# Attention and int8 layer kernel: the first batch's stages up to its stacks written out ahead of the slots, the weight of the second layer quantised inside them

## The chip, the cores and the metric

The kernel runs on one core of a Trainium2 chip. The metric is the device time of one launch in microseconds (us), lower is better. Besides TensorE (PE), VectorE (DVE), ScalarE (ACT) and GpSimd (POOL), which compute, the sync engine (SP) issues most of the transfers; ACT issues some as well. PSUM, where TensorE writes, has eight banks of 128 partitions x 512 fp32 numbers.

## What is computed

Sixteen batches of 512 tokens x 256 features go through a normalised attention with 16 heads of 16 features, and then through a normalised product in int8 arithmetic. Cut to what matters:

```python
x  = L0_attn_x                                  # (16, 512, 256), fp32
n1 = (x - mean(x)) / sqrt(var(x) + 1e-5)
q, k, v = (split_heads(n1 @ w + b) for w, b in ((wq, bq), (wk, bk), (wv, bv)))
q, k = rope(q, k)                               # x1*cos - x2*sin, x1*sin + x2*cos
attn = softmax(einsum("bhqd,bhkd->bhqk", q, k) * 16 ** -0.5)
x  = x + merge_heads(attn @ v) @ wo + bo
n2 = (x - mean(x)) / sqrt(var(x) + 1e-5)
ls = max(absmax(n2, axis=2), 1e-12) / 127       # one scale a token
rs = max(absmax(rhs, axis=0), 1e-12) / 127      # one scale a column of the 256x256 rhs
acc = int8(round(n2 / ls)) @ int8(round(rhs / rs))
out = x + acc * ls * rs
```

## The kernel before

**Slots.** The program is a list of slots, from -37 on. In a slot each engine does a fixed sequence of small pieces, one head of one batch being the measure: four transposed score products (`scoresT`, L864), two pairs of row score products (`scores`, L879), four exponentials (L567), two row maxima (L697), and, in between, at three positions A, C and E of the slot, one "unit" of projection work. Batch b runs 16 slots behind batch b-1, so most slots work on three batches. The numbers at the top of the file say at which slot of its batch a stage stands: the load of x at -37, its statistics at -34, the normalisation on POOL at -27, the units `xT` (transposes) at -24, `q` and `k` from -21 on, `v` from -12 on, the row maxima from -7 on, and head 0 at slot 0.

**The one shared bank.** All units (`xT`, `q`, `k`, `v`, `maxT`, `wo`, `xqT`, `ffn`) write into one PSUM bank, `shared`. `unit` on PE waits until the unit before it has been moved out (`shared_free`), and the mover (ACT or DVE) waits for `shared_full`. `q` and `k` are done in four units of 128x256 each. The other banks are two for `scoresT`, four for `scores` and one for `y_acc`.

**From q and k to the stacks.** ACT moves the units into `qk` and adds the bias (L543). POOL does the rope (L497 to L504, six instructions for q and six for k). Then q and k are each split into three bf16 parts: ACT rounds (L581), POOL subtracts (L459), ACT rounds again, POOL subtracts again. SP copies the parts into `q_stack` and `k_stack` (L385), 24 transfers of 128 KB for one batch. The first row score product of a batch waits for all 24 (`stack_loaded`).

**The rhs.** At slot -12, ahead of that slot's own work, `turn_rhs` on PE and `quantise_rhs` on DVE turn `rhs`, take its column maxima, scale and round it, and turn it back, all of it through `shared`, step by step: PE L801, DVE L631 to L645, PE L807, DVE L647, PE L811, DVE L649. PE waits there until DVE is done with the last step; the `v` units of batch 0 stand behind it.

**Order.** Each engine runs its list strictly in the order written. Batch 0's stages stand in the slots -37 to -8, where there are no scores of another batch beside them.

## Time and profile before

| | us |
|---|---|
| median of three runs (1162.59 to 1165.58) | 1165.26 |
| the profiled execution, its device time | 1165.82 |
| the profiled execution, its span in the trace | 1163.8 |

| engine | busy, us | share of the span |
|---|---|---|
| TensorE | 1057.3 | 91% |
| VectorE | 837.5 | 72% |
| ScalarE | 765.7 | 66% |
| GpSimd | 633.7 | 54% |

The profiled execution is 0.56 us above the median, and 2.0 us of it lie outside the span. The table of 40 slices of 29 us each shows TensorE at 4, 4 and 8 tenths in the first three, at 9 or more from the fourth to the 37th, and at 7, 3 and 2 in the last three. The chain of work that ended last goes through TensorE for 76% of the span, VectorE for 11% and ScalarE for 5%.

### The profile page before, as it was taken

What the parts mean: (1) busy time and instruction counts of PE and PEld (TensorE: products, weight loads), DVE (VectorE), ACT (ScalarE), POOL (GpSimd) and SP (SyncE); (2) the same over time, 40 slices, a digit from 0 to 9 for tenths busy, and PEclk for the clock granted to TensorE, in tenths of its full rate; (3) what the DMA queues carried; (4) which work ended last, traced back from release to release, by engine and by line L of the source; (5) the groups of instructions that cost most, each with busy time, mean ns of one, the idle gap of its engine ahead of it and who ended that gap; (6) DMA issues with size and microseconds to landing.
All of it is one profiled execution on the core that took longest, in us unless ns stands there. A gap on an engine that the chain in (4) does not pass through costs nothing.

```text
span 1163.8 us, 16530 instructions
## 1 busy us (share of the span) xinstructions
PE 1057.3 (91%) x5578; PEld 446.4 (38%) x5578; DVE 837.5 (72%) x1143; ACT 765.7 (66%) x1474; POOL 633.7 (54%) x681
## 2 busy tenths in 40 slices
PE   4488999999999999999999999999999999999732
PEld 2242434444444444444344444444444444423211
DVE  2457677877878787887878777778878787788332
ACT  1216787767777777767777777777677777777600
POOL 3726262757567564657576575646575665521243
PEclk9998999999999999999999999999999999999965
DMA  3302124232334333342424343332424242320220
GB/s 110 103 24 95 34 83 102 68 99 66 114 71 128 75 107 89 89 111 54 110 57 124 74 125 79 101 93 77 93 71 117 60 129 57 115 70 21 57 64 18
DMA packets 95381, 97.09 MB, mean 83 GB/s; under 512 B 15554, under 2 KB 90946, under 8 KB 95298
## 3 DMA queue, kind: packets, MB, share of 16 engines
q1 hardware_dynamic: 93346, 94.47, 29.7%
q10 hardware_dynamic: 1952, 1.58, 0.5%
q8 instruction: 44, 0.72, 0.3%
q14 instruction: 39, 0.32, 0.1%
HBM read 27.27 MB, written 8.91 MB: 31 GB/s over the span
## 4 chain that ended last, share of the span: by engine, by line
PE 76%; DVE 11%; ACT 5%; issue 4%; POOL 2%; DMA 1%; POOLq 0%; SPq 0%; ACTq 0%; DVEq 0%
PE y_acc L897 19%; PE scoresT L864 17%; PE scores L879 15%; PE shared L850 13%; PE shared L841 10%; DVE rowmax L697 5%; ACT probs L567 4%; DVE f_amax L762 1%; DVE f L679 1%; PE shared L824 1%; PE shared L834 1%; ACT xqT L551 1%; DVE y_recip L750 1%; PE shared L828 1%; DMA yT<-recips 0%
## 5 line engine op out<-in xcount | busy, mean ns | idle before, releaser
L697 DVE TENSOR_REDUCE rowmax<-scores 128x2 f32<-128x1024 f32 x512 | 618.6, 1219 | 146.5 <-PE scores L879 144.6
L567 ACT ACTIVATE probs<-scoresT 128x512 f32<-128x512 f32 x1024 | 597.9, 601 | 171.2 <-PE scoresT L864 157.8
L864 PE MATMUL scoresT<-q_stack,k_stack 98*128 98x512 bf16 x1024 | 387.7, 383 | 18.6 <-ACT probs L567 14.4
L879 PE MATMUL scores<-k_stack,q_stack 96*128 96x512 bf16 x1024 | 308.6, 383 | 2.9 <-DVE rowmax L697 2.7
L897 PE MATMUL y_acc<-probs,v_ones 128*17 128x512 f32 x2048 | 270.3, 600 | 1.7 <-ACT y_quad L596 1.7
L864 PEld LDWEIGHTS scoresT<-q_stack,k_stack 98*128 98x128 bf16 x1024 | 97.7, 97 | 238.1 <-ACT probs L567 171.9
L879 PEld LDWEIGHTS scores<-k_stack,q_stack 96*128 96x128 bf16 x1024 | 100.7, 99 | 100.3 <-DVE rowmax L697 7.7
L543 ACT ACTIVATE qk<-shared,bqk 128x256 f32<-128x256 f32 x128 | 61.0, 477 | 73.6 <-PE shared L841 73.6
L497 POOL TENSOR_TENSOR parts<-qk,cos_sb 128x512 f32<-128x512 f32 x32 | 47.9, 1496 | 97.4 <-ACT qk L543 97.4
L459 POOL TENSOR_TENSOR parts<-qk,parts 128x1024 bf16<-128x1024 f32 x32 | 68.2, 2132 | 52.5 <-ACT parts L581 52.5
L500 POOL TENSOR_TENSOR parts<-qk,sin_sb 128x512 f32<-128x512 f32 x32 | 41.0, 1281 | 102.4 <-ACT qk L543 102.4
L486 POOL TENSOR_TENSOR f<-x,f 128x1024 f32<-128x1024 f32 x15 | 35.4, 2362 | 109.9 <-DVE f L679 109.9
L581 ACT CAST parts<-qk 128x512 bf16<-128x512 f32 x128 | 78.5, 617 | 13.9 <-POOL qk L504 12.0
L850 PE MATMUL shared<-wo_sb,yT 128*128 128x256 f32 x256 | 73.2, 410 | 6.8 <-DVE yT L755 4.6
L841 PE MATMUL shared<-xnT,wq_sb 128*128 128x256 f32 x256 | 73.4, 412 | 2.7 <-ACT qk L543 1.8
L850 PE MATMUL shared<-wv_sb,xnT 128*128 128x256 f32 x256 | 73.3, 411 | 2.1 <-DVE v_ones L669 1.6
L841 PE MATMUL shared<-xnT,wk_sb 128*128 128x256 f32 x256 | 71.5, 403 | 2.9 <-ACT qk L543 2.3
L897 PEld LDWEIGHTS y_acc<-probs,v_ones 128*17 128x17 f32 x2048 | 34.0, 95 | 104.4 <-issue 89.3
L459 POOL TENSOR_TENSOR qk<-qk,parts 128x1024 f32<-128x1024 f32 x32 | 67.7, 2139 | 0.0
L472 POOL TENSOR_SCALAR f<-f,f_inv 128x256 f32<-128x256 f32 x60 | 27.7, 480 | 63.7 <-DVE f_inv L766 63.7
L850 PEld LDWEIGHTS shared<-wo_sb,yT 128*128 128x128 f32 x256 | 47.5, 197 | 37.6 <-issue 17.8
L841 PEld LDWEIGHTS shared<-xnT,wq_sb 128*128 128x128 f32 x256 | 48.8, 202 | 29.1 <-ACT qk L543 11.1
(80 smaller groups left out, 900.7 us busy)
## 6 DMA issues: line engine op xcount, KB each, us to landing
q_stack<-parts SPq DMA_DIRECT2D x192, 128.0 KB
k_stack<-parts SPq DMA_DIRECT2D x192, 128.0 KB
xn<-in_L_attn_x_dram SPq DMA_DIRECT2D x17, 512.0 KB, 8.0
y_raw<-y_quad SPq DMA_DIRECT2D x128, 64.0 KB
yT<-recips SPq DMA_DIRECT2D x32, 256.0 KB
x<-in_L_attn_x_dram SPq DMA_DIRECT2D x15, 512.0 KB, 4.2
out_dram<-f SPq DMA_DIRECT2D x15, 512.0 KB, 5.2
q_stack<-maxparts SPq DMA_DIRECT2D x128, 4.0 KB, 1.7
```

The lines of the kernel that those rows point to most:

```text
L459: nc.gpsimd.tensor_tensor(rest, whole, parts[:, which, n], ALU.subtract).then_inc(rest_done, 1)
L497: nc.gpsimd.tensor_tensor(rope[:, which, 0, :], first, cos_sb[:, :], ALU.mult)
L500: nc.gpsimd.tensor_tensor(rope[:, which, 1, :], second, sin_sb[:, :], ALU.mult)
L543: nc.scalar.activation(qk[:, half, which, tokens], shared[:, 0:T // 2], ACT.Identity, bias=bqk[:, half, which:which + 1]).then_inc(shared_ ...
L567: nc.scalar.activation(probs[:, h % 8, kt, :], scoresT[kt % 2][:, :], ACT.Exp, scale=SCALE).then_inc(exp_done, 1)
L581: last = nc.scalar.copy(parts[:, which, n, half], qk[:, half, which, :])
L697: nc.vector.tensor_reduce(rowmax[:, g % 2, col:col + 2], scores[pair][:, :, :], AX.X, ALU.max).then_inc(rowmax_done, 1)
L841: last = nc.tensor.matmul(shared[:, 0:T // 2], w[:, k, half, :], xnT[:, k, tokens], start=(k == 0), stop=(k == KT - 1))
L850: last = nc.tensor.matmul(shared[:, u * D:(u + 1) * D], rows[:, k, t * P:(t + 1) * P], weights[:, k, :], start=(k == 0), stop=(k == KT - 1))
L864: nc.tensor.matmul(scoresT[kt % 2][:, :], k_stack[:, parity(b), h, kt * P:(kt + 1) * P], q_stack[:, parity(b), h, :], start=True, stop=Tru ...
L879: last = nc.tensor.matmul(scores[pair][:, u, :], q_stack[0:ROWS, parity(b), h, qt * P:(qt + 1) * P], k_stack[0:ROWS, parity(b), h, :], sta ...
L897: last = nc.tensor.matmul(y_acc[LANE * j:LANE * j + VW, :], v_ones[:, parity(b), kt, h, :], probs[:, h % 8, kt, :], start=(kt == 0), stop= ...
```

## The change

Batch 0 no longer has the stages `xT`, `q`, `k`, `v`, their normalisation, rope, splitting and stack copies in the slots. Each engine does its share of them in a piece written out ahead of the first slot, which is now -21:

- x of batch 0 comes in four transfers of 128 KB, first in SP's queue; the weights wq and wk and the rope tables now stand in ACT's queue, and rhs, wo and bo are issued by ACT after its first copy.
- Normalisation: the statistics stay on DVE and follow the four transfers; DVE and no longer POOL applies scale and shift, before it the weights are permuted; POOL works out scale and shift.
- Transposes go to the two `scoresT` banks, q and k to the four `scores` banks in units of 128x512, v to the `scoresT` banks again. PE waits for no mover between q, k and v.
- DVE moves q and k out of PSUM, adds the bias and multiplies by cos or sin in one instruction (`scalar_tensor_tensor`), then subtracts and adds. ACT rounds. POOL subtracts for q, DVE for k. SP issues 18 of the 24 stack transfers and ACT six.
- x of batch 1 is asked for when batch 0's transposes are done; the stages of batch 1 and all later ones stay where they were in the slots.
- The rhs becomes three more units of batch 0: `("rhs", 0)` at slot 1 E, `("rhs", 1)` at slot 3 E, `("rhs", 2)` at slot 9 C. The instructions are the same. Its scratch space moves out of `probs` into `f` and `x2`.

The diff, cut to its core:

```diff
+RHS_UNITS = [("rhs", 0, 1, E), ("rhs", 1, 3, E), ("rhs", 2, 9, C)]
+FIRST, END = LOAD_X + 16, 16 * (B - 1) + STORE + 1
...
@@ sync
-            for n, w in enumerate((wq, wk)):
-                sp.dma_start(w_raw[:, n], w.rearrange("(k p) n -> p k n", p=P)).then_inc(weights_loaded, 16)
+            for n in range(TT):
+                sp.dma_start(xn[:, n, :], x_tok[0][:, n, :]).then_inc(first_x[n], 16)
...
+            sp.wait_ge(first_xT, 2)
+            sp.dma_start(xn[:, :, :], x_tok[1]).then_inc(x_loaded, 16)
+            sp.wait_ge(first_rounded, 1)
+            put_parts(0, 0, 0)
+            sp.wait_ge(first_rounded, 2)
+            put_parts(0, 0, 1)
+            sp.wait_ge(first_rounded, 3)
+            put_parts(0, 1, 0)
+            sp.wait_ge(first_rest_q, 2)
+            put_parts(0, 0, 2)
@@ gpsimd
+            scale_and_shift(0, ln1_stats, mv1, ln1, ln1_rstd)
+            q_whole = qk[:, :, 0, :]
+            pool.wait_ge(first_rounded, 1)
+            nc.gpsimd.tensor_tensor(q_whole, q_whole, parts[:, 0, 0], ALU.subtract).then_inc(first_rest_q, 1)
+            pool.wait_ge(first_rounded, 2)
+            nc.gpsimd.tensor_tensor(parts[:, 0, 2], q_whole, parts[:, 0, 1], ALU.subtract).then_inc(first_rest_q, 1)
@@ scalar
+            act.wait_ge(first_xT, 1)
+            nc.scalar.copy(xnT[:, 0, :], scoresT[0][:, :]).then_inc(first_xnT_act, 1)
...
+            act.wait_ge(first_rope, 1)
+            take_first(0, 0)
+            act.wait_ge(first_rest_q, 1)
+            take_first(0, 1)
+            act.wait_ge(first_rope, 2)
+            take_first(1, 0)
+            act.wait_ge(first_rest_k, 1)
+            take_first(1, 1)
+            act.wait_ge(first_rounded, 4)
+            put_first_k(1)
+            act.wait_ge(first_rest_k, 2)
+            put_first_k(2)
@@ vector
+            dve.wait_ge(ln1_rstd, 4)
+            for n in range(TT):
+                nc.vector.tensor_scalar(xn[:, n, :], xn[:, n, :], ln1[:, 1, n:n + 1], ln1[:, 3, n:n + 1],
+                                        ALU.mult, ALU.add).then_inc(first_ln, 1)
...
+                        last = nc.vector.scalar_tensor_tensor(
+                            out=target, in0=scores[which][:, half, :], scalar=bqk[:, half, which:which + 1],
+                            in1=table[:, :], op0=ALU.add, op1=ALU.mult)
...
+            rope_first(0)
+            rope_first(1)
+            dve.wait_ge(bias_loaded, BIAS_LOADS)
+            move_first_v(0)
+            move_first_v(1)
+            k_whole = qk[:, :, 1, :]
+            dve.wait_ge(first_rounded, 3)
+            nc.vector.tensor_tensor(k_whole, k_whole, parts[:, 1, 0], ALU.subtract).then_inc(first_rest_k, 1)
+            move_first_v(2)
+            move_first_v(3)
+            dve.wait_ge(first_rounded, 4)
+            nc.vector.tensor_tensor(parts[:, 1, 2], k_whole, parts[:, 1, 1], ALU.subtract).then_inc(first_rest_k, 1)
@@ tensor
-            pe.wait_ge(wperm_made, 1)
...
+            for which, w in enumerate((wq_sb, wk_sb)):
+                for half in range(2):
+                    for k in range(KT):
+                        if which == half == 0 and k == 1:
+                            pe.wait_ge(first_xnT_dve, 1)
+                        last = nc.tensor.matmul(scores[which][:, half, :], w[:, k, half, :], xnT[:, k, :],
+                                                start=(k == 0), stop=(k == KT - 1))
+                    last.then_inc(first_units, 1)
```

TensorE at the start of the program. Before, down to the first row scores (`scores` from the stacks):

```order
L828 MATMUL shared<-ident,xn 128x128 x8
L841 MATMUL shared<-xnT,wq_sb 128x256 x8
L841 MATMUL shared<-xnT,wk_sb 128x256 x8
L801 MATMUL shared<-ident,probs 128x128 x4
L807 MATMUL shared<-ident,probs 128x128 x4
L811 MATMUL shared<-probs 128x256
L850 MATMUL shared<-wv_sb,xnT 128x256 x8
L828 MATMUL shared<-ident,xn 128x128 x8
L879 MATMUL scores<-k_stack,q_stack 128x512 x10
```

And now, in the same stretch:

```order
L828 MATMUL scoresT<-ident,xn 128x128 x8
L838 MATMUL scores<-xnT,wq_sb 128x512 x4
L838 MATMUL scores<-xnT,wk_sb 128x512 x4
L844 MATMUL scoresT<-wv_sb,xnT 128x256 x8
L862 MATMUL shared<-ident,xn 128x128 x8
L932 MATMUL scores<-k_stack,q_stack 128x512 x10
```

The three rhs steps (L801, L807, L811) are gone from between k and v, and what follows v, batch 1's transposes and the row scores, is the same.

VectorE behind the second `maxT` unit (slot 1, which is PE's `maxT` of heads 4 to 7). Before:

```order
L662 SCALAR_TENSOR_TENSOR maxparts<-shared,maxparts 16x128
L697 TENSOR_REDUCE rowmax<-scores 128x2 x7
L669 TENSOR_TENSOR v_ones<-shared,bv_all 128x16x16
L697 TENSOR_REDUCE rowmax<-scores 128x2
```

And now (`f` and `x` here are rhsT and the scratch in `x2`):

```order
L700 SCALAR_TENSOR_TENSOR maxparts<-shared,maxparts 16x128
L734 TENSOR_REDUCE rowmax<-scores 128x2
L669 COPY f<-shared 128x512
L671 TENSOR_REDUCE x<-f 128x2
L673 TENSOR_SCALAR x<-x 128x2
L675 RECIPROCAL x<-x 128x2
L678 TENSOR_SCALAR f<-f,x 128x256
L679 TENSOR_SCALAR x<-ident,x 128x128
...
L682 TENSOR_SCALAR f<-f 128x512
L734 TENSOR_REDUCE rowmax<-scores 128x2 x4
L684 CAST rhs_q<-shared 128x512
L734 TENSOR_REDUCE rowmax<-scores 128x2 x2
```

Nine instructions (L678 and L679 each stand there twice) now lie between the second row maximum of slot 1 and the first of slot 2.

## Rows read from the trace of the kernel before

**Rows 1.** Windows: start and end, busy us (instructions) per engine, PEclk, DMA share, GB/s

```profile
0.00:20.00 20.00, 4.85 (x14) 3.12 (x15) 4.66 (x21) 3.14 (x5) 4.92 (x17) 1.00 0.58 161
40.00:60.00 20.00, 6.41 (x14) 3.57 (x14) 13.06 (x11) 3.41 (x6) 15.14 (x15) 1.00 0.36 118
200.00:264.00 64.00, 62.91 (x348) 27.10 (x340) 52.18 (x72) 47.18 (x92) 39.58 (x42) 1.00 0.31 82
```

**Rows 2.** Chain that ended last, in order of time: start us, us, what

```profile
1.72 4.71 DMA xn<-in_L_attn_x_dram
6.53 1.42 DVE bn L710 x4
...
10.76 2.18 POOL xn L444 x4
...
16.72 2.06 PE shared L841 x4
...
37.88 1.13 PE shared L801 x4
...
55.34 2.09 PE shared L850 x4
...
65.78 1.13 PE shared L828 x4
...
68.68 0.87 PE scores L879 x2
```

**Rows 3.** Timeline of VectorE in the rhs stage: start us, us, what

```profile
39.03 0.69 DVE L631 COPY probs<-shared 128x512 f32<-128x512 f32 x1 [17.44 <-PE shared L801]
...
40.48 1.27 DVE L635 TENSOR_SCALAR probs<-probs 128x2 f32<-128x2 f32 x1
...
49.41 2.24 DVE L645 TENSOR_SCALAR probs<-probs 128x512 f32<-128x512 f32 x1
```

**Rows 4.** Timeline of GpSimd beside it

```profile
42.91 4.25 POOL L459 TENSOR_TENSOR qk<-qk,parts 128x1024 f32<-128x1024 f32 x2
```

**Rows 5.** Groups by line and shape, whole run: count, busy us, mean ns, idle before

```profile
L669 DVE TENSOR_TENSOR v_ones<-shared,bv_all 128x256 f32<-128x256 f32 x64 | 27.0, 422 | 27.5 <-PE shared L850 27.5
```

**Rows 6.** Groups by line and shape, from 0 to 140 us

```profile
L581 ACT CAST parts<-qk 128x512 bf16<-128x512 f32 x16 | 9.4, 614 | 9.3 <-POOL qk L504 7.4 <-POOL qk L459 1.9
L459 POOL TENSOR_TENSOR parts<-qk,parts 128x1024 bf16<-128x1024 f32 x4 | 8.5, 2135 | 2.2 <-ACT parts L581 2.2
```

**Rows 7.** One line's instructions: shortest/median/longest ns, first and last start

```profile
L755 DVE TENSOR_TENSOR yT<-y_raw,yT x16: 1215/1215/2529, 198.6 to 1128.3; 128x1024 f32<-128x1024 f32 x16
```

**Rows 8.** Timeline of SP's queue: stack copies of batch 0

```profile
33.60 3.88 SPq L385 DMA_DIRECT2D q_stack<-parts  x6
...
54.91 1.47 SPq L385 DMA_DIRECT2D k_stack<-parts  x2
```

**Rows 9.** Windows, as rows 1, while SP issues stack copies without a break

```profile
52.00:56.00 4.00, 2.70 (x8) 1.49 (x7) 1.12 (x2) 0.00 (x0) 3.39 (x7) 1.00 0.54 185
```

**Rows 10.** Timeline of TensorE: a 128x256 unit, then slots 2 and 3

```profile
80.85 1.13 PE L841 MATMUL shared<-xnT,wq_sb 128*128 128x256 f32 x4
...
97.59 0.38 PE L864 MATMUL scoresT<-q_stack,k_stack 98*128 98x512 bf16 x1
100.50 0.39 PE L864 MATMUL scoresT<-q_stack,k_stack 98*128 98x512 bf16 x1 [2.53 <-ACT probs L567]
100.73 0.60 PE L879 MATMUL scores<-k_stack,q_stack 96*128 96x512 bf16 x2
```

**Rows 11.** Timeline of VectorE in slots 1 to 3

```profile
95.69 3.46 DVE L697 TENSOR_REDUCE rowmax<-scores 128x2 f32<-128x1024 f32 x3
101.36 1.23 DVE L697 TENSOR_REDUCE rowmax<-scores 128x2 f32<-128x1024 f32 x1 [2.21 <-PE scores L879]
```

**Rows 12.** Timeline of GpSimd in slots 1 to 3

```profile
98.04 1.26 POOL L504 TENSOR_TENSOR qk<-parts,qk 128x512 f32<-128x512 f32 x1
99.26 4.21 POOL L459 TENSOR_TENSOR qk<-qk,parts 128x1024 f32<-128x1024 f32 x2
104.12 2.12 POOL L459 TENSOR_TENSOR parts<-qk,parts 128x1024 bf16<-128x1024 f32 x1 [0.65 <-ACT parts L581]
```

**Rows 13.** Windows of one microsecond, as rows 1

```profile
98.00:99.00 1.00, 0.00 (x0) 0.00 (x0) 1.00 (x2) 0.00 (x0) 1.00 (x2) 1.00 0.35 89
103.00:104.00 1.00, 0.54 (x2) 0.14 (x2) 1.00 (x1) 1.00 (x4) 0.47 (x1) 0.50 0.53 172
109.00:110.00 1.00, 1.00 (x5) 0.86 (x4) 0.00 (x0) 0.60 (x1) 0.91 (x2) 0.73 0.55 192
```

More of the change, by code:

```diff
@@ L65 @@
 FINAL_ADD, STORE = 43, 44
-BIAS_SLOT = -23
-RHS_SLOT = -12
+AHEAD = ("xT", "q", "k", "v")
 A, C, E = range(3)
@@ L177, in quad_step, with filled, batch_at, batch_after_first @@
+UNIT_AT = unit_table()
+ORDER = {UNIT_AT[key]: count for count, key in enumerate(sorted(UNIT_AT))}
+def filled(name, n, b):
+    return ORDER[name, n, b] + 1 if (name, n, b) in ORDER else 0
+def batch_at(slot, offset):
+    return next((b for b in range(B) if place(b, offset) == slot), None)
+def batch_after_first(slot, offset):
+    b = batch_at(slot, offset)
+    return None if b == 0 else b
+def wait(eng, sem, value):
+    if value > 0:
+        eng.wait_ge(sem, value)
 def quad_step(slot):
@@ L331, in _, with put_parts @@
         def _(sp):
[L333 to L349 removed]
+            def put_parts(b, which, part):
+                stack = (q_stack, k_stack)[which]
+                for g, pair in enumerate(GROUPS):
+                    if pair[which] != part:
+                        continue
+                    for half in range(2):
+                        sp.dma_start(stack[2 * g + half:ROWS:ROWS // HALF, b % 2],
+                                     parts[:, which, part, half, :]).then_inc(stack_loaded, 16)
@@ L350, in slot @@
+            put_parts(0, 0, 0)
[5 more added lines that the diff above has]
+            put_parts(0, 0, 2)
+            def slot(s):
+                b = batch_after_first(s, LOAD_X)
+                if b is not None and b > 1:
+                    source = x_tok[b]
+                    wait(sp, shared_full, filled("xT", KT - 1, b - 1))
                     sp.dma_start(xn[:, :, :], source).then_inc(x_loaded, 16)
@@ L369, in slot @@
                 for part in range(3):
-                    for which, stack in enumerate((q_stack, k_stack)):
-                        b = batch_at(s, r, STACK[part][which])
+                    for which in range(2):
+                        b = batch_after_first(s, STACK[part][which])
                         if b is None:
@@ L416, in slot @@
                     sp.dma_start(target, ffn_rows(b)[:, :, :]).then_inc(stored, 16)
-            slots(sp, slot)
+            for s in range(FIRST, END):
+                slot(s)
             sp.wait_ge(stored, 16 * B)
@@ L785, in _, with slot @@
-            slots(dve, slot)
+            def slot(s):
+                row_maxima(s, 0)
+                unit(s, A)
+                ln1_sums_of(s, 0)
+                row_maxima(s, 1)
+                unit(s, C)
+                normalise_y(s)
+                ln1_sums_of(s, 1)
+                quant_scale(s)
+                unit(s, E)
+                ln2_reuse(s)
+                ln2_sums_of(s)
+            for s in range(FIRST, END):
+                slot(s)
         @block.tensor
@@ L817, in unit @@
+            for n in range(TT):
+                for k in range(KT):
+                    last = nc.tensor.matmul(scoresT[n // 2][:, n % 2 * D:(n % 2 + 1) * D], xnT[:, k, n * P:(n + 1) * P],
+                                            wv_sb[:, k, :], start=(k == 0), stop=(k == KT - 1))
+                last.then_inc(first_units, 1)
+            pe.wait_ge(stack_ones, 16)
+            def unit(s, pos):
+                found = UNIT_AT.get((s, pos))
                 if found is None:
```

593 lines of the change are left out of this document (291 added, 302 removed).

## The prediction

> **What bounds the kernel now.** I read the windows first. A batch takes 64 us in the steady part, and TensorE is busy for 62.91 of them [rows 1]: nothing that other engines do faster there can move the end. The change leaves that part alone, so what it is worth must be read ahead of it. There TensorE is busy for 4.85 of the first 20 us and for 6.41 of the 20 us from 40 on [rows 1]. Second, the chain: it shows what those stretches wait for. x lands at 6.43 (1.72 + 4.71), statistics and normalisation last until 12.94, the units of q and k run from 16.72 to 37.8, the rhs from 37.88 to 55.3, v from 55.34 to 65.7, batch 1's transposes from 65.78, and the first row scores on the chain come at 68.68 [rows 2]. From there on the lists of the engines are the same in both kernels, but for the three rhs units. So the question is in two parts: when do the row scores start, and what do the rhs units cost where they stand now.
>
> **The start, step by step.** All times are those of the span.
> x: the four pieces and wq, wk are together the 1 MB that was in flight before; I keep 6.4 for the last piece. Its statistics are a quarter of 1.42, and from the end of all four to the normalisation took 10.76 - 7.95 = 2.8 [rows 2], which holds the aggregation and POOL's four small operations: 6.4 + 0.4 + 2.8 = 9.6. The permutation of the weights (1.6 us on DVE) lies under POOL's operations.
> Normalisation on DVE: four times 256 columns. No such row is there; the nearest, an addition of 256 columns out of PSUM, takes 0.42 [rows 5], which makes 1.7 at the upper end; at the lower end I put half of that, as an estimate. I take 1.0: 10.6. The last pair of transposes is half of 1.13, and a copy of 512 columns on DVE is 0.69 [rows 3]: q starts at 11.8, where it was 16.72.
> q and k: the columns are as many as before, 2.06 for four times 256 [rows 2], but PE no longer waits for a mover between units: four units of 2.1 are done at 13.9, 16.0, 18.1 and 20.2.
> Rope on DVE: four operations out of PSUM at 0.69 each, of which two can be done only after the second unit, then two of 512 columns from SBUF at half of 1.215 [rows 7]: q at 16.0 + 1.4 + 1.2 = 18.6. ACT rounds q (two times 0.61, [rows 6]): 19.8. POOL subtracts, 2.14 [rows 6]: 21.9. k is in PSUM at 20.2, its products end at 21.6, its two sums at 22.8 to 23.1. ACT rounds q again until 23.1, then k until 24.3. POOL's second subtraction runs from 23.1 to 25.2, DVE's first one for k, 1.2 us, from 24.3 or from 25.2 on, say until 26.4. ACT until 27.6, DVE until 28.8.
> Then DVE does the statistics of batch 1, 1.42 + 0.4: 30.6. POOL's small operations 2.3 and its normalisation 2.18: 35.1. Batch 1's transposes and the first row scores follow as before, 68.68 - 65.78 = 2.9 [rows 2]. **The row scores stand at 38.0 in place of 68.7: 30.7 us gained.** v is hidden: it runs on PE from 20.2 to 24.4.
>
> **What is hidden beside it.** The 24 stack copies: SP issues six in 3.88 us [rows 8], 0.65 each, so its 18 take from 19.8 to 31.5; ACT's six stand between 27.6 and 31.5. Before, one queue moved 185 GB/s at a DMA share of 0.54 [rows 9]; by share, two queues may reach some 340 GB/s against 400 asked, which is under 1 us late. With 2 to 3 us to landing they are in at 34.5, 3.5 us before they are needed. If that cover goes, the loss starts there. x of batch 1 is asked for at 11.1 and not needed before 28.8.
>
> **A rule against the change.** DVE subtracts for k now while POOL subtracts for q. The one DVE operation with two SBUF inputs in the trace takes 1215 ns in at least half of 16 cases and 2529 in the longest [rows 7], so most of its cases meet nothing, and one seems to have waited. The Trainium skill, page "SBUF — State Buffer", section "Who interferes with whom", says that such an instruction contends with a GpSimd one that reads SBUF and that the second of the two waits for the other to end. By that rule k's subtraction starts at 25.2, as I have it; without it at 24.3, and the rows would stand 0.9 us earlier.
>
> **The rhs in the slots.** What it was: from 39.03 to 51.65 on DVE, 12.6 us [rows 3], for work that is about 3 us if nothing stands in its way (two operations of 0.69, and seven short ones). The rest is waiting for GpSimd: the fixed 128x2 operation took 1.27 us, the 128x512 one 2.24 [rows 3], while POOL ran its instructions of 2.12 without a gap [rows 4]; one DVE operation gets in at each end of a POOL instruction.
> Where it is now: DVE ends slot 1's row maxima at 96.9 on the clock of before (the first of three at 95.69, [rows 11]). Copy and maximum: 98.4. The 128x2 operation waits for POOL's L504 to end at 99.3 [rows 12]. The next waits for the first L459, until 101.4, the next for the second, until 103.5. Then POOL has nothing: its next piece, at 104.12 [rows 12], needs ACT's rounding in slot 3, ACT needs a transposed score that stands behind slot 3's row scores on PE, and those wait for DVE's row maxima of slot 2. So the last four run freely in some 1.1 us: 104.6. Row maximum, 1.22: PE gets on at 105.8, where it did so at 100.73 [rows 10], a place where it had already waited 2.5 us for ACT. **Cost: 5.1 us.** Bounds: without POOL in the way the chain ends at 100, and slot 3's row scores go at 101.3, cost about 1; if every operation waits as before it ends at 109.5, cost 10. Queued behind DVE's chain are the row maxima of slot 2, behind them PE's scores, behind those ACT's exponentials.
> PE's own part: four transposes twice and one product, 1.13 + 1.13 + 1.2 at the slow rate, less than half of that each at the fast one. The first set lies in the wait; the others cost **1.3** (0.9 to 2.3), since TensorE is the bound from slot 4 on. The two late moves on DVE (0.69 and 0.42) lie under PE.
>
> **The clock.** In the first 78 us four 128x256 products take 2.06, at 80.85 they take 1.13 [rows 2, 10], the column for the clock reading 1.00 in both. Later it is plain: after a gap of 2.53 us on PE (98 to 100.5) the granted clock falls from 1.00 to 0.50, the 2.4 and 1.2 GHz levels, reads 0.50 from 103 on and is back between 109 and 110 [rows 13], with PE busy in between. That stretch is paid for today. With the rhs there, PE stands still for about 4 us instead of 2.5, so the slow stretch starts about as early and ends about 3 us later. At half rate that is **1.5** (0 to 4).
>
> **Sum.** -30.7 + 5.1 + 1.3 + 1.5 = -22.8. Against the profiled execution, 1165.8 - 22.8 = 1143.0; against the median it would be 1142.5. A difference of 0.3%, 3.5 us, is about what can be told from no change here.
>
> **The rivals.**
> 1. The rhs costs next to nothing in the slots: POOL's instructions leave gaps, cost 1 for DVE, no longer slow clock: -30.7 + 1 + 1.3 = -28.4, 1137.4. For it: DVE is idle for 2.2 us at that place anyway [rows 11]. Against it: POOL runs L504 and twice L459 back to back just there [rows 12]. 13%.
> 2. The rhs costs as much as before, 10, and the clock 4: -30.7 + 10 + 2.3 + 4 = -14.4, 1151.4. For it: before, each of six operations waited. Against it: POOL's own work hangs on the stalled engines. 12%.
> 3. The stacks are late, not batch 1's normalisation. 3.15 MB at 185 GB/s [rows 9], if two queues give no more than one, are 17 us from 19.8: 36.9, plus 2.5 to landing, 39.4, and further if the parts come late: 1.5 to 4 us worse, 1144.5 to 1147. 10%.
> 4. Slower: the chain on DVE. It is the one new thing in the path of all engines. It decides the sign only when it holds PE for over 30 us, that is if nine operations waited for more than 3 us each, longer than the longest POOL instruction beside them [rows 4]. 1%.
> 5. The start is not shortened, because something I count as hidden takes the place of the rhs and of the waits (the bias and rope loads behind the weights in ACT's queue): it would have to be 25 us late, while DMA is at a share of 0.58 in the first 20 us [rows 1]. 2%.
>
> **How the numbers follow.** My forecast, 1138.5 to 1148, has 62%. With rivals 1 to 3 it is 97%. The bounds of the single terms give 1135 (rows 1.5 earlier, cost 1) to 1152. I leave out the outer halves of rivals 1 and 2: **1136 to 1151**. Faster by over 0.3%: 97%; within 0.3%: 2%; slower: 1%.
>
> **What would show it.** The first row scores at 38 (36 to 40), after POOL's normalisation of batch 1 and not after a DMA. In the DVE timeline behind the second row maximum of slot 1, nine operations over 7.7 us, three of them with lengths that end with a POOL instruction. A gap of about 4 us on PE ahead of slot 3's row scores, and a stretch at clock 0.50 a little longer than 6.6 us. From slot 10 on every row 23 us earlier than before. I am wrong if the row scores wait for the stacks, if the chain on DVE takes 3 or 12 us, or if the steady part no longer takes 64 us a batch.

## The result, and the profile after

| | before | after |
|---|---|---|
| median of the runs, us | 1164.99 | 1147.00 |
| lowest to highest of the four runs of after | | 1144.69 to 1148.35 |
| profiled execution's own time | 1165.8 | 1148.35 |
| its span | 1163.8 | 1146.3 |

The ratio of the times is 0.9847, with a 95% interval from 0.9826 to 0.9869: 18.0 us faster by the medians, 17.5 by the spans. Run again beside the last experiments, the same kernel gave 1146.07 against 1165.46, ratio 0.983 (0.9817 to 0.9843).

> The changed kernel itself, unaltered, beside the others of this call, as their base. 1146 to 1148, as before.

The steady part is as it was. Windows of after (start and end, busy us and instructions of PE, PEld, DVE, ACT and POOL, granted clock, DMA share, GB/s); they answer to the last of [rows 1] and to [rows 9]:

```profile
200.00:264.00 64.00, 62.90 (x348) 26.78 (x347) 50.63 (x70) 47.27 (x92) 39.58 (x42) 1.00 0.35 92
...
28.00:40.00 12.00, 1.15 (x6) 0.67 (x4) 7.92 (x16) 3.41 (x6) 4.96 (x8) 0.66 0.53 177
```

TensorE is busy for 62.90 of 64 us, as before. So nearly everything stands ahead of it, and the timeline of TensorE shows when the row scores (L932) start:

```profile
15.53 6.73 PE L838 MATMUL scores<-xnT,wq_sb 128*128 128x512 f32 x8 [0.56 <-ACT xnT L482]
22.10 3.60 PE L838 MATMUL scores<-xnT,wk_sb 128*128 128x512 f32 x8
25.53 3.62 PE L844 MATMUL scoresT<-wv_sb,xnT 128*128 128x256 f32 x16
41.49 1.09 PE L862 MATMUL shared<-ident,xn 128*128 128x128 f32 x4 [12.35 <-POOL xn L392]
...
47.36 1.89 PE L932 MATMUL scores<-k_stack,q_stack 96*128 96x512 bf16 x4 [2.93 <-DMA q_stack<-parts]
...
78.56 0.39 PE L917 MATMUL scoresT<-q_stack,k_stack 98*128 98x512 bf16 x1 [2.09 <-ACT probs L554]
83.76 1.03 PE L932 MATMUL scores<-k_stack,q_stack 96*128 96x512 bf16 x2 [4.81 <-DVE rowmax L734]
```

The same timeline of before has:

```profile
68.47 1.91 PE L879 MATMUL scores<-k_stack,q_stack 96*128 96x512 bf16 x4
```

Three differences make up the result. The row scores start at 47.36, where they started at 68.47: **21.1 us earlier**. From there to slot 3's row scores it takes 83.76 - 47.36 = 36.4, where it took 100.73 - 68.47 = 32.3 [rows 10]: **4.1 given back**. That leaves 17.0, and the lead is still 17.0 near the end, where VectorE takes a maximum at 1098.61 (L799) that it took at 1115.60 (L762) before. Another 0.5 comes in the last 50 us, which the change does not touch; what it is isn't located.

The 4.1 are themselves a sum. From the transposed score product ahead of the wait to slot 3's row scores it takes 83.76 - 78.56 = 5.2, where it took 100.73 - 100.50 = 0.2 [rows 10]: the wait on VectorE costs 5.0. Up to that product 0.8 was won (31.2 from the first row scores, where it was 32.0). TensorE was back at its fast rate sooner: the second 128x256 unit behind the first row scores takes 1.25 us here and 1.99 before. It takes 1.07 in the repeat of this kernel and 1.99 in the run with the first rhs unit moved, so this part comes and goes.

The first item is 9.4 us late against the predicted 38.0, in two pieces. Batch 1's transposes stand at 41.49 and not at 35.1: 6.4. And the row scores wait 2.93 us more, for a stack copy. The start also varies from one kernel to the next without a change to it: the repeat of after and four of the runs below have the same program up to the first stack copy, and in the six traces the products of q start at 14.38 to 15.53 and take 4.94 to 6.57, and the first copy is issued at 23.46 to 26.23. This trace is the latest of the six, so up to 2.8 of the 6.4 are not there each time. The chain that ended last, in order of time, shows one of the first steps and the copies (start, us, what):

```profile
9.51 1.27 POOL ln L379
...
34.92 0.94 SPq L272
...
38.59 1.30 SPq L272
...
39.94 7.38 DMA q_stack<-parts
```

The chain runs over SP's issues (L272) to a copy of q. An issue takes 0.94 to 1.30 there while ACT issues beside it, and the last copy is 7.38 us on its way. ACT's six issues take 6.84, 1.14 each; before, SP's took 0.65 [rows 8]. The window 28:40 above gives the reason: DMA share 0.53 and 177 GB/s with two queues at work, where one queue had 0.54 and 185 [rows 9]. Two queues moved no more than one.

The second item, on VectorE's timeline in slot 1. The chain behind the second row maximum, from 74.87 until the next one can start at 82.49:

```profile
74.87 0.67 DVE L669 COPY f<-shared 128x512 f32<-128x512 f32 x1
...
76.29 1.09 DVE L673 TENSOR_SCALAR x<-x 128x2 f32<-128x2 f32 x1
...
77.62 1.97 DVE L678 TENSOR_SCALAR f<-f,x 128x256 f32<-128x256 f32 x1
79.51 2.14 DVE L679 TENSOR_SCALAR x<-ident,x 128x128 f32<-128x128 f32 x1
81.57 0.34 DVE L678 TENSOR_SCALAR f<-f,x 128x256 f32<-128x256 f32 x1
81.83 0.28 DVE L679 TENSOR_SCALAR x<-ident,x 128x128 f32<-128x128 f32 x1
82.15 0.43 DVE L682 TENSOR_SCALAR f<-f 128x512 f32<-128x512 f32 x1
82.49 3.57 DVE L734 TENSOR_REDUCE rowmax<-scores 128x2 f32<-128x1024 f32 x3
```

GpSimd beside it:

```profile
76.10 1.25 POOL L458 TENSOR_TENSOR qk<-parts,qk 128x512 f32<-128x512 f32 x1
77.32 4.24 POOL L414 TENSOR_TENSOR qk<-qk,parts 128x1024 f32<-128x1024 f32 x2
```

L678 and L679 stand there twice each, once with GpSimd at work (1.97, 2.14) and once with GpSimd idle (0.34, 0.28). The long ones end as GpSimd's instructions end (77.35, near 79.45, 81.56).

### The profile page after: what moved, and what is told of

The parts are those of the page before. It is cut to its first block, busy times and chain, and to the rows that moved or that the text cites. A ratio compares the mean times of both kernels' runs of the same rounds, so it can differ in the third digit from the quotient of the medians.

```text
span 1146.3 us, 16323 instructions
## 1 busy us (share of the span) xinstructions
PE 1043.1 (91%) x5562; PEld 438.8 (38%) x5562; DVE 846.7 (74%) x1162; ACT 761.7 (66%) x1465; POOL 612.6 (53%) x663
## 3 DMA queue, kind: packets, MB, share of 16 engines
q10 hardware_dynamic: 3312, 2.89, 0.8%
## 4 chain that ended last, share of the span: by engine, by line
PE 75%; DVE 11%; ACT 5%; issue 4%; DMA 2%; POOL 2%; SPq 1%; POOLq 0%; ACTq 0%; DVEq 0%
PE y_acc L950 19%; PE scoresT L917 17%; PE scores L932 15%; PE shared L901 12%; PE shared L892 8%; DVE rowmax L734 5%; ACT probs L554 3%; DVE f_amax L799 2%; DVE f L717 1%; PE shared L858 1%; PE shared L885 1%; SPq L272 1%; ACT xqT L538 1%; DVE y_recip L787 1%; DMA q_stack<-parts 1%
## 5 line engine op out<-in xcount | busy, mean ns | idle before, releaser
L917 PE MATMUL scoresT<-q_stack,k_stack 98*128 98x512 bf16 x1024 | 387.7, 383 | 17.5 <-ACT probs L554 13.3
L932 PE MATMUL scores<-k_stack,q_stack 96*128 96x512 bf16 x1024 | 308.9, 383 | 10.6 <-DVE rowmax L734 7.4
L932 PEld LDWEIGHTS scores<-k_stack,q_stack 96*128 96x128 bf16 x1024 | 100.6, 99 | 109.0 <-DVE rowmax L734 12.8
L530 ACT ACTIVATE qk<-shared,bqk 128x256 f32<-128x256 f32 x120 | 57.2, 477 | 59.6 <-PE shared L892 59.6
L414 POOL TENSOR_TENSOR parts<-qk,parts 128x1024 bf16<-128x1024 f32 x30 | 63.9, 2131 | 58.6 <-ACT parts L568 58.6
L454 POOL TENSOR_TENSOR parts<-qk,sin_sb 128x512 f32<-128x512 f32 x30 | 38.5, 1283 | 97.1 <-ACT qk L530 97.1
L451 POOL TENSOR_TENSOR parts<-qk,cos_sb 128x512 f32<-128x512 f32 x30 | 45.3, 1509 | 79.7 <-ACT qk L530 79.7
L568 ACT CAST parts<-qk 128x512 bf16<-128x512 f32 x120 | 73.9, 617 | 6.3 <-POOL qk L458 6.3
L901 PE MATMUL shared<-wv_sb,xnT 128*128 128x256 f32 x240 | 64.7, 392 | 0.0
L892 PE MATMUL shared<-xnT,wq_sb 128*128 128x256 f32 x240 | 64.4, 390 | 0.3
L892 PE MATMUL shared<-xnT,wk_sb 128*128 128x256 f32 x240 | 63.2, 385 | 0.7 <-DVE maxparts L700 0.7
L414 POOL TENSOR_TENSOR qk<-qk,parts 128x1024 f32<-128x1024 f32 x30 | 63.4, 2136 | 0.0
L892 PEld LDWEIGHTS shared<-xnT,wq_sb 128*128 128x128 f32 x240 | 43.7, 193 | 23.3 <-DVE f L717 10.2
```

Of the source, the lines that this page charges most:

```text
L414: nc.gpsimd.tensor_tensor(rest, whole, parts[:, which, n], ALU.subtract).then_inc(rest_done, 1)
L451: nc.gpsimd.tensor_tensor(rope[:, which, 0, :], first, cos_sb[:, :], ALU.mult)
L454: nc.gpsimd.tensor_tensor(rope[:, which, 1, :], second, sin_sb[:, :], ALU.mult)
L530: nc.scalar.activation(qk[:, half, which, tokens], shared[:, 0:T // 2], ACT.Identity, bias=bqk[:, half, which:which + 1]).then_inc(shared_ ...
L568: last = nc.scalar.copy(parts[:, which, n, half], qk[:, half, which, :])
L892: last = nc.tensor.matmul(shared[:, 0:T // 2], w[:, k, half, :], xnT[:, k, tokens], start=(k == 0), stop=(k == KT - 1))
```

## The experiments

Three theories on the missing part of the gain, and one on what was given back:

- **A**: the chain of batch 0 is 6.4 late because of its own first steps (landing of x, the waits ahead of the normalisation, the products of q).
- **B**: the row scores then wait for the stacks, and these are bound by the DMA engines, not by the queues that issue them. Rival: by the issuing, or by k's subtractions.
- **C**: the 4.1 given back is the rhs chain on VectorE, prolonged by GpSimd. Rival: it belongs to the new start (clock, banks) and would be there without it.

### The rhs chain: before with the rhs in the slots only

The kernel before, with the three rhs units where after has them. The code ahead of the slots is otherwise that of before.

```diff
+RHS_UNITS = [("rhs", 0, 1, E), ("rhs", 1, 3, E), ("rhs", 2, 9, C)]
...
-    found = sorted((place(b, slot), pos, name, n, b) for b in range(B) for name, n, slot, pos in UNITS)
+    found = sorted((place(b, slot), pos, name, n, b) for b in range(B) for name, n, slot, pos in UNITS + (RHS_UNITS if b == 0 else []))
```

> The kernel before with one part of the change alone: the three rhs units in slots 1, 3 and 9, everything else in the old order. Theory: v follows k on PE at 37.9, but the row scores then wait for batch 1's normalisation on GpSimd, which ends at 55.8, and for the last stack copy, about 59. Row scores at 59 in place of 68.5, less 4 us for the chain in slot 1: about 5.5 us faster than before, 1159.5. If the 17.4 us that the rhs took ahead of v were all on the path: 13 us faster, 1152.

Measured: 1162.17 (1161.2 to 1163.15), ratio 0.997 (0.9958 to 0.9981). Timeline of TensorE, then of VectorE:

```profile
56.38 1.08 PE L812 MATMUL shared<-ident,xn 128*128 128x128 f32 x4 [8.09 <-POOL xn L449]
...
59.78 1.89 PE L880 MATMUL scores<-k_stack,q_stack 96*128 96x512 bf16 x4 [0.52 <-DMA k_stack<-parts]
```

```profile
92.38 2.14 DVE L647 TENSOR_SCALAR x<-ident,x 128x128 f32<-128x128 f32 x1
```

The row scores start 8.7 us earlier than before (68.47), and slot 3's start at 96.63, 36.85 later, against 32.3: 4.6 are given back by the same chain with the same lengths. That leaves 4.1 at slot 3; the median says 3.1, where 5.5 had been expected. **Moving the rhs alone is worth 3 us, not the 12 to 17 it took where it stood**: when it goes, batch 1's normalisation on GpSimd is late next (8.09 of idle TensorE in the first row above), and what is left is half eaten in slot 1.

### The rhs chain: its place alone

The changed kernel with one number changed: the first rhs unit stands in slot -12, where TensorE and VectorE have nothing to do.

```diff
-RHS_UNITS = [("rhs", 0, 1, E), ("rhs", 1, 3, E), ("rhs", 2, 9, C)]
+RHS_UNITS = [("rhs", 0, -12, E), ("rhs", 1, 3, E), ("rhs", 2, 9, C)]
```

> The changed kernel with the first rhs unit moved from slot 1 to slot -12, that is behind batch 1's statistics on DVE, while PE waits for batch 1's normalisation and then for the stack copies. Theory A (the DVE chain of 7.6 us in slot 1 holds row maxima, and with them PE for 4.8 us ahead of slot 3): the gap on PE there shrinks to the 2.5 us it had before the change, and the kernel is 4 to 5 us faster than the changed one, 1142 to 1143. Rival B (the gap only takes the place of waits that come later anyway, since ACT and GpSimd are late with batch 1's parts): within 1.5 us of the changed kernel.

Measured: 1141.07 (1140.55 to 1142.54), ratio 0.9789 (0.9776 to 0.9802). VectorE, operations of the chain that were long in slot 1 (the last of the nine starts at 38.23):

```profile
35.37 0.66 DVE L669 COPY f<-shared 128x512 f32<-128x512 f32 x1
...
36.78 0.18 DVE L673 TENSOR_SCALAR x<-x 128x2 f32<-128x2 f32 x1
...
37.19 0.35 DVE L678 TENSOR_SCALAR f<-f,x 128x256 f32<-128x256 f32 x1
```

And TensorE ahead of slot 3:

```profile
46.69 1.89 PE L932 MATMUL scores<-k_stack,q_stack 96*128 96x512 bf16 x4 [3.29 <-DMA q_stack<-parts]
...
78.63 0.61 PE L917 MATMUL scoresT<-q_stack,k_stack 98*128 98x512 bf16 x1 [2.54 <-ACT probs L554]
79.03 1.06 PE L932 MATMUL scores<-k_stack,q_stack 96*128 96x512 bf16 x2
```

The chain takes 3.4 us in place of 7.6, L673 takes 0.18 in place of 1.09, and from the first row scores to slot 3's it is 32.34, the 32.3 of before to a tenth. The wait on VectorE is gone and the one on ACT (2.54) is back at its old length [rows 10]. Theory C holds, and its rival falls: the new start costs the slots nothing. The median is 5.9 below after's, and 0.7 of that is the earlier start of the row scores (46.69), which lies within what the start varies by. GpSimd is not idle beside the moved chain: it runs small operations of 0.20 to 1.02 us and then batch 1's normalisation. What is missing there are the instructions of 2.1 us each.

### All three rhs units into the wait for the stacks

```diff
-RHS_UNITS = [("rhs", 0, 1, E), ("rhs", 1, 3, E), ("rhs", 2, 9, C)]
+RHS_UNITS = [("rhs", 0, -12, E), ("rhs", 1, -8, C), ("rhs", 2, -7, C)]
```

> As rhs_early, and the second rhs unit between batch 1's two transposes (slot -8), the third in slot -7. PE has 2.9 us of waiting for the last stack copies there, and the two units take some 3.5 us with their moves. Theory A: the row scores start at 47.4 to 48.5, the two units no longer cost PE 1 us in slots 3 and 9, so within 1 us of rhs_early. If the units in slots 3 and 9 cost the 1.3 us of the prediction, it is 0.5 to 1 us faster than rhs_early; if they cost nothing there, up to 1 us slower.

Measured: 1139.66 (1138.23 to 1142.51), ratio 0.9782 (0.9765 to 0.9798). The second unit (L876) lies between the two pairs of transposes, and the wait for the stacks shrinks to 0.60:

```profile
41.10 1.12 PE L876 MATMUL shared<-ident,f 128*128 128x128 f32 x4 [0.74 <-ACT xnT L524]
...
44.72 1.89 PE L932 MATMUL scores<-k_stack,q_stack 96*128 96x512 bf16 x4 [0.60 <-DMA q_stack<-parts]
```

The row scores start 2.7 us before the earliest time that was expected, and the units are not the reason: the first stack copy was issued at 23.46 in this trace, the earliest of the six, and from there to the row scores it is 21.3 us.

The intervals of this run and the one before it overlap: the last two units are worth 1.4 us by the medians, which these runs can't tell from nothing.

### The copies: one queue for all

```diff
+            sp.wait_ge(first_rounded, 4)
+            put_parts(0, 1, 1)
+            sp.wait_ge(first_rest_k, 2)
+            put_parts(0, 1, 2)
...
-            act.wait_ge(first_rounded, 4)
-            put_first_k(1)
-            put_first_k(2)
```

> The changed kernel with all 24 stack copies of batch 0 in SP's queue. Theory C (the copies are bound by what the DMA engines do with them, 185 GB/s at a share of 0.54 whichever queue issues them): 24 copies of 128 KB take 17 us at least, the last one lands at 45 to 47.5 as now, and the time is within 1.5 us of the changed kernel. Rival D (a queue is bound by its issue, 0.65 us a copy, and two queues add up): the last copy lands some 3 us later than with two queues, 50, and the kernel is 3 us slower.

Measured: 1148.38 (1147.6 to 1150.93), ratio 0.9857 (0.9843 to 0.9871). SP's queue, the row scores, and the window from 28 to 40:

```profile
25.21 6.52 SPq L272 DMA_DIRECT2D q_stack<-parts  x10
...
37.32 3.86 SPq L272 DMA_DIRECT2D k_stack<-parts  x6
```

```profile
48.69 1.89 PE L933 MATMUL scores<-k_stack,q_stack 96*128 96x512 bf16 x4 [5.24 <-DMA k_stack<-parts]
```

```profile
28.00:40.00 12.00, 0.12 (x1) 0.00 (x0) 6.89 (x15) 2.84 (x6) 5.57 (x9) 0.61 0.54 179
```

One queue moves 179 GB/s, two move 177. And the last copy does not wait to be issued: all 24 issues are done at 41.18 (37.32 + 3.86), 7.5 us before the row scores start. Still, from the first issue to the row scores it is 23.5 us with one queue and 47.36 - 26.23 = 21.1 with two, so the row scores come between what theory and rival had expected. The second queue is worth 2.4 there, not a half; where these 2.4 arise isn't located. In the time it is 1.4 by the medians, and the intervals overlap: the chain happened to be 1.0 earlier in this run.

### The copies: k's subtractions on GpSimd

Both subtractions of k go from VectorE to GpSimd, behind those of q.

```diff
-            nc.vector.tensor_tensor(k_whole, k_whole, parts[:, 1, 0], ALU.subtract).then_inc(first_rest_k, 1)
+            nc.gpsimd.tensor_tensor(k_whole, k_whole, parts[:, 1, 0], ALU.subtract).then_inc(first_rest_k, 1)
```

> The changed kernel with k's two subtractions for batch 0 on GpSimd, behind q's, as they were before the change. Theory C (the row scores start when the stack copies have landed, and these are bound by the 185 GB/s from their first one at 26 us on): k's third part comes some 2 us later, but the copies queue anyway; the row scores stay within 1 us of 47.4 and the time within 1.5 us of the changed kernel. Rival (the chain through k's subtraction and batch 1's normalisation sets the start, as the prediction had it): 1.8 us later and slower.

Measured: 1146.08 (1145.17 to 1147.88), ratio 0.9835 (0.9822 to 0.9848), no difference from after. First issue at 24.14, row scores at 45.04, which is 20.9 (that both are 2 us earlier than in after is the variation of the start). The values of k come later in the chain and nothing is lost: the wait is for the copies' own time.

```profile
45.04 1.46 PE L932 MATMUL scores<-k_stack,q_stack 96*128 96x512 bf16 x3 [2.60 <-DMA k_stack<-parts]
```

### The first steps: loads and weights rearranged

The rope tables and the biases of q and k go to SP's queue behind x, and ACT, not VectorE, permutes the weights. ACT issues the loads of wv and its bias behind that.

```diff
+            sp.wait_ge(first_x[TT - 1], 16)
+            sp.dma_start(cos_sb[:, :], cos).then_inc(rope_loaded, 16)
+            sp.dma_start(sin_sb[:, :], sin).then_inc(rope_loaded, 16)
...
-                        last = nc.vector.tensor_copy(
+                        last = nc.scalar.copy(
                             w[:, k, half, :].rearrange("p (d h) -> p d h", h=H),
```

> The changed kernel with its start shortened ahead of the copies: the rope tables and the biases of q and k go to SP's queue behind x, the weights are permuted by ACT in place of DVE. The statistics of x's last piece should end at 6.5 in place of 8.84 and GpSimd's first operation take 0.2 in place of 1.25 us, so q starts 3 us earlier and with it the first stack copy. Theory C: everything up to the landing of the last copy moves by as much, 3 us faster than the changed kernel, 1144. Rival (TensorE takes up its fast clock at 22 us whatever it did before): q's units take the same 6.7 us, but k's are slow in part, 1.5 to 2 us are given back and the gain is 1 to 1.5 us.

Measured: 1142.64 (1142.04 to 1143.73), ratio 0.9804 (0.9791 to 0.9817). TensorE:

```profile
12.15 5.86 PE L839 MATMUL scores<-xnT,wq_sb 128*128 128x512 f32 x8 [0.55 <-ACT xnT L492]
17.84 3.60 PE L839 MATMUL scores<-xnT,wk_sb 128*128 128x512 f32 x8
...
43.06 1.89 PE L933 MATMUL scores<-k_stack,q_stack 96*128 96x512 bf16 x4 [2.89 <-DMA q_stack<-parts]
```

q starts 3.4 earlier than in after, and everything behind it 4.3 earlier: the first issue at 21.98 instead of 26.23, the row scores at 43.06 instead of 47.36, the time 4.4 less. Against the six traces with the old start, q is 2.2 to 3.4 earlier and the first issue 1.5 to 4.3; the time is 3.4 less than that of the repeat of after. The rival on the clock falls: k's products run at the fast rate from 17.84 on (3.60 us for the eight), so that rate isn't bound to a fixed time of 22 us. The distance from the first issue to row scores is again 21.1. Theory A holds for what stands ahead of q, 3.4 of its 6.4 us. B holds too: in the six traces with two queues in which the copies are waited for, 24 of them take 20.8 to 22.1 us from first issue to use, whatever comes earlier or later on the engines.

### The copies: fewer of them to wait for

With 21 us fixed for 24 copies, waiting for 16 should save about a third. The row scores of batch 0 contract 64 of the 96 stack rows (one part of the computation is left out for that batch), and the rows are laid out anew so that these 64 come from 16 copies. First with the eight rows of a copy 8 apart, where they were 12 apart:

```diff
+def stack_rows(g, half):
+    return slice(2 * g + half, 64, 8) if g < 4 else slice(64 + 2 * (g - 4) + half, ROWS, 4)
...
-                        sp.dma_start(stack[2 * g + half:ROWS:ROWS // HALF, b % 2],
+                        sp.dma_start(stack[stack_rows(g, half), b % 2],
...
+                    rows = 4 * HD if b == 0 else ROWS
```

> The changed kernel, but batch 0's row scores use 64 of the 96 stack rows (the products with the third parts are left out of the row maxima alone, which the softmax tolerates), and so wait for 16 of the 24 copies, which are issued first. Theory C: the wait for the copies ahead of the row scores (2.9 us) goes, the row scores start behind batch 1's second transpose, at 44.5, and the kernel is 2 to 3.5 us faster than the changed one, 1143.5 to 1145. Rival (something else is due at 47 as well, such as v or batch 2's x): no gain.

Measured: 1237.03 (1228.03 to 1241.97), ratio 1.061 (1.0578 to 1.0642): **72 us slower than before**. Windows as above, and the row scores:

```profile
28.00:40.00 12.00, 0.77 (x4) 0.34 (x2) 7.54 (x16) 3.42 (x6) 4.96 (x9) 0.64 0.56 103
300.00:364.00 64.00, 59.76 (x323) 25.45 (x322) 46.31 (x60) 43.05 (x83) 36.71 (x41) 0.97 0.36 83
```

```profile
48.14 1.88 PE L945 MATMUL scores<-k_stack,q_stack 64*128 64x512 bf16 x4 [4.09 <-DMA k_stack<-parts]
```

The DMA engines are as busy (0.56) and move 103 GB/s in place of 177. The new layout holds in every batch, so TensorE now waits in all of them: 59.76 of 64. The Trainium skill, page "SBUF — State Buffer", section "Door 1: The DMA port swizzle (why `[64,N]` ≈ `[32,N]`)", says that certain bits of a partition's number choose the port its data go through. By that rule eight rows 8 apart reach four ports, and eight rows 4 or 12 apart reach eight. So the next run changes only that function:

```diff
 def stack_rows(g, half):
-    return slice(2 * g + half, 64, 8) if g < 4 else slice(64 + 2 * (g - 4) + half, ROWS, 4)
+    first = 32 * (g // 2) + 2 * (g % 2) + half
+    return slice(first, 32 * (g // 2) + 32, 4)
```

> rows64 with one number changed: the eight rows of a stack copy lie 4 apart in place of 8 (the changed kernel has them 12 apart). In rows64 the copies moved 103 GB/s at a DMA share of 0.56, in the changed kernel 177 to 185 at 0.53, over the whole run, and the kernel took 1237 us. Theory E (what slowed it is where the eight rows of a copy lie, not the 64 rows of the product or the order of the copies): the Trainium skill, page 'SBUF — State Buffer', section 'Door 1: The DMA port swizzle', gives eight rows 8 apart four ports and eight rows 4 or 12 apart eight ports; the rate is back at 175 or more and the time at or below that of the changed kernel, 1143.5 to 1147. With theory C as well, the row scores start at 44.5 and it is 1144. Rival (the split wait or the order of copies slowed it): stays near 1237.

Measured: 1150.6 (1148.05 to 1157.94), ratio 0.9885 (0.9859 to 0.9912).

```profile
28.00:40.00 12.00, 0.63 (x3) 0.66 (x4) 5.79 (x13) 1.75 (x4) 5.43 (x9) 0.67 0.52 168
300.00:364.00 64.00, 62.90 (x348) 27.23 (x348) 50.66 (x70) 47.14 (x92) 39.07 (x43) 1.00 0.34 93
```

```profile
42.40 1.89 PE L946 MATMUL scores<-k_stack,q_stack 64*128 64x512 bf16 x4
```

The spacing was the loss: 168 GB/s (175 or more was expected), 62.90 of 64, and 86 us back. The trace agrees with the page. And the row scores start at 42.40 with no wait for a DMA, 18.3 after the first issue at 24.11. Yet the time is 3.6 us worse than after's. Part of the reason shows in the last of the next runs.

### Versions meant to be the best

Three combinations: the two working edits (rhs units in the wait, loads and weights) together; these with the 64 rows at spacing 8; these with the 64 rows at spacing 4.

> rhs_wait and loads2 together, layout untouched. Gains of 7.3 and 4.4 against the changed kernel's 1147.0, if they add: 1135.5. The second rhs unit lies between batch 1's transposes, where the copies are still waited for 1 us; both move by the same 3 to 4 us. If they overlap in part: 1137.

> rhs_wait, rows64 and loads2 together. If the three gains add up (7.3 for rhs_wait, 2.5 to 3 for each of the others, less 1 us since the second rhs unit then lies on the path between batch 1's transposes): 1134 to 1136, faster than every kernel so far. If the rhs units take back what the earlier row scores give: 1138.

> rhs_wait, loads2 and rows64_by4 together. With the copies no longer waited for, the row scores start behind batch 1's second transpose, about 1 us earlier than in best2: 1134 to 1136 if theory E holds, over 1200 if it does not.

| | median us | ratio (95%) |
|---|---|---|
| loads and rhs | 1137.80 | 0.9765 (0.9752 to 0.9777) |
| and 64 rows, 8 apart | 1224.31 | 1.0513 (1.0482 to 1.0544) |
| and 64 rows, 4 apart | 1151.15 | 0.9879 (0.9866 to 0.9892) |

The first is the fastest kernel of all, 9 us ahead of after (8 ahead of its repeat) and 27 ahead of before. The two gains do not add up in full, 1135.5 was expected for that: against rhs units in the wait alone the row scores start 2.15 us earlier (42.57 for 44.72) and the time is 1.9 less, not 4.4. The last was to be faster still and is 13 us slower. Its windows, behind those of the first at the same places:

```profile
48.00:52.00 4.00, 4.00 (x13) 2.55 (x12) 2.67 (x3) 0.47 (x1) 0.00 (x0) 0.62 0.00 0
52.00:56.00 4.00, 3.64 (x15) 1.76 (x13) 2.91 (x4) 1.42 (x3) 2.49 (x2) 1.00 0.00 0
```

```profile
48.00:52.00 4.00, 4.00 (x9) 1.80 (x8) 2.26 (x3) 0.47 (x1) 0.00 (x0) 0.50 0.00 0
52.00:56.00 4.00, 4.00 (x10) 1.97 (x8) 2.04 (x2) 0.47 (x1) 1.85 (x2) 0.50 0.00 0
...
72.00:76.00 4.00, 4.00 (x10) 1.29 (x10) 2.19 (x2) 2.24 (x5) 0.00 (x0) 0.50 0.00 0
76.00:80.00 4.00, 3.87 (x13) 1.20 (x12) 2.06 (x4) 2.63 (x7) 2.17 (x2) 0.82 0.01 2
```

With 96 rows in the product TensorE is back at 2.4 GHz from about 51 on. With 64 rows it works almost without a pause and is at 1.2 GHz until about 77, with 10 instructions in 4.00 us of work where the other kernel has 15 in 3.64. These 26 us more at half rate are worth 13, and that is where the gain went. The other run with 64 rows came back at about 52, but its second slow stretch lasts 17 us (76.4 to 93.5, worked out from the windows of its first and last microsecond, 0.70 and 0.76) where after's lasts 10. TensorE works for 13.3 us of it (80.2 to 93.5), in after for 6.2: 7 us more, worth 3.5. The start had won 5.0; another 1.4 are gone by slot 3 (80.23, against 83.76), and the rest of the loss isn't located. So a longer slow stretch goes with the 64 rows in both runs; whether the rows themselves cause it was not tried, and stays open.

## Why the prediction was right, and where it was wrong

In time it said 1143.0 with 1136 to 1151; it came to 1147.0. The sign was right, and so was where the time is won and where given back. The size was 22.8, against 18.0 by the medians and 17.5 by the spans, and in it are errors that partly cancel: 9.6 too much gain at the start, 3.8 too much cost behind it, and 0.5 won in the last stage that I had not counted. That the sum came within 4 us is in part luck.

- **What bounds the kernel**: right. The steady batch takes 64 us with 62.90 of TensorE in it, and 17.0 of the 17.5 stand ahead of 90 us.
- **"The row scores stand at 38.0 in place of 68.7"**: wrong, 47.36. The start is worth 21.1 and not 30.7. Three steps failed: what stands ahead of q (3.7 late), the count of the units (2.4) and the cover of the copies (3.0). The rope adds 0.3.
- **"Four units of 2.1 are done at 13.9, 16.0, 18.1 and 20.2"**: a step that failed, a miscount. 2.06 is the price of 256 columns [rows 2], and eight such units stand between 16.7 and 37.8, four for q and four for k. The four units of after have 512 columns each: 16.5 us at that rate and not 8.4. q took 6.57 (15.53 to 22.10) for the 4.2 that I had. k came out at 3.4 (22.10 to 25.53) for my 4.2, because TensorE was at its fast rate by then: luck, since the sum has k at the slow one with half its columns. TensorE works from 15.53 on without gaps; before, with 0.56 between the units, the slow rate lasted until after 78. Whether the missing gaps are the reason was not tried: before, TensorE also worked from 68.47 to 78 with gaps of 0.2 to 0.5 us alone and stayed slow.
- **Ahead of q**: 3.7 late at q's start. x landed 1.9 later than in before's trace; GpSimd's first operation on 128x4 took 1.25 (0.19 in batch 1, at 37.22) while VectorE permuted the weights beside it, the work that I had put "under POOL's operations" at no cost; the normalisation took 1.38 for my 1.0. With loads and weights moved, q starts at 12.15, against 11.8 predicted. So this part of the sum was sound once its cover was, and the cover is the step that failed.
- **Behind q**: the steps kept their distances. From q's rope done to batch 1's transposes I had 35.1 - 18.6 = 16.5 and it took 41.49 - 25.03 = 16.5.
- **"By share, two queues may reach some 340 GB/s"**: the third step that failed, and rival 3, with 10%, was what happened. The copies moved 177 GB/s at a share of 0.53 with two queues, 179 at 0.54 with one. I took the share of 0.54 as room left over. In this trace it is all that these copies can get: each writes eight rows, and from 28 to 40 the share is 0.52 to 0.56 in every run with the new start, with one queue or two. The Trainium skill, page "DMA: Bandwidth & Descriptors", section "Why a DMA increments its semaphore by 16 and not by 1", says that the number of engines a transfer is spread over is the largest one up to 16 that divides the outer size on both sides. For eight rows that is 8 of 16, and the trace agrees with 0.54, a little above a half. The second queue does not bring in the other eight: the share stays there. The wait was 2.93, inside rival 3's 1.5 to 4, and 2.89 with a chain 4.3 us earlier: copies and transposes move together, so it adds to the error of the chain.
- **The rule on VectorE and GpSimd**: it was seen. k's first subtraction took 2.10 (30.77 to 32.87) while GpSimd ran its own from 29.67 to 31.79, and the second, with GpSimd idle, 1.23. GpSimd's and VectorE's timelines of after:

```profile
29.67 2.12 POOL L401 TENSOR_TENSOR parts<-qk,parts 128x1024 bf16<-128x1024 f32 x1 [1.25 <-ACT parts L491]
```

```profile
30.77 2.10 DVE L659 TENSOR_TENSOR qk<-qk,parts 128x1024 f32<-128x1024 f32 x1 [0.54 <-ACT parts L491]
...
34.08 1.23 DVE L663 TENSOR_TENSOR parts<-qk,parts 128x1024 bf16<-128x1024 f32 x1 [0.54 <-ACT parts L491]
```

  The price of 0.9 was right (2.10 - 1.23); it is not on the path, since the copies end last, and with both on GpSimd the time stays the same.
- **The rhs chain in slot 1**: right in size. 7.6 us for nine operations (7.7 predicted), three of them prolonged up to the end of a GpSimd instruction and the last three at full speed. I had the reciprocal (L675) wait as the second of the three; it did not, and the first L679 did. The wait cost 5.0 for 5.1, less the 0.8 that TensorE's sooner fast rate gave back in this trace. Rivals 1 and 2 (1 and 10) are both excluded.
- **The clock, +1.5, and TensorE's own part, +1.3**: the step that failed is the price of "the slow stretch starts about as early and ends about 3 us later". Windows of after, where the clock falls and where it is back:

```profile
79.00:80.00 1.00, 0.00 (x0) 0.00 (x0) 1.00 (x2) 1.00 (x3) 1.00 (x2) 0.86 0.54 178
...
89.00:90.00 1.00, 1.00 (x4) 0.31 (x3) 0.90 (x1) 0.47 (x1) 0.57 (x1) 0.52 0.50 158
```

  The granted clock is 0.50 from 79.7 to 90.0 (worked out from the 0.86 and the 0.52), 10.2 us; before it was 6.8 (102.7 to 109.5, from 0.86 and 0.73 in the same way). The 3 us more are there, but 4.0 of the stretch lie in the gap, where TensorE has nothing to do. It worked at the slow rate for 6.2 us, before for 6.4: nothing lost, where I had half of the 3 us. Two waits that before had behind slot 3 (0.18 and 0.46) are gone, which pays for the rhs's products: the lead is 17.0 at slot 3 and 16.9 behind the last of the three units (a row maximum's transpose at 125.96, before at 142.86). Together 0.1 was lost where I had 2.8.
- **What would show it**: I named "the row scores wait for the stacks" as a sign that I am wrong. It is the row at 47.36. The gap ahead of slot 3's row scores is 4.81 and not about 4, with 2.09 more ahead of the one product before it. From slot 10 on the rows are 17 us earlier, not 23.

## What to carry to other kernels

Count the units between two marks in a timeline, and check count times duration against the distance, before you add durations up: here eight units stood as a repeated row. A DMA share below one is not free room; look for a stretch in which two queues issue, or take the rate of one as the limit for the same shape of copy. And a short chain of small operations belongs where VectorE is idle and GpSimd runs no long instructions: the same nine operations cost 7.6 us in slot 1 and 3.4 in the wait ahead of the row scores, and one number moved them there. A row that moves by 1 or 2 us between two traces is no effect of an edit until the traces of an unchanged start have been laid beside each other: here its first copy stood at 23.5 to 26.2.

## What was not expected of the hardware

- Eight destination rows 8 apart: 103 GB/s at a DMA share of 0.56; 4 apart 168, 12 apart 177. By 8 in place of 4 alone the kernel went from 1150.6 to 1237.0.
- TensorE took up the fast rate at about 22 us in the changed kernel, near the end of q's 6.6 us of products without a gap, and in the kernel before not until about 79, with 0.56 us between units of 2.08. The same products of q took 4.94 to 6.57 us in six traces. The column for the clock reads 1.00 in both until its first recorded change, so ahead of that the rate must be read from the durations.
- Issuing a copy takes an engine 0.65 us when one queue does it, and 0.94 to 1.30 when two do.
- In the fastest kernel with 64-row products added, TensorE was granted 0.50 from 48 to about 77 although it was busy for 3.8 to 4.0 of every 4 us. The cause is open.
